# VectorE's gate products moved behind the feed-forward tiles in a fused attention and feed-forward kernel

### What is the reference?

```python
h = _layernorm(x) * (1 + ca) + sa
q, k, v, a, g = split(h @ w_in.T, 5)
q = q * rsqrt(mean(q * q) + RMS_EPS)              # over each head of 16 channels
a = clip(sigmoid(a + 2.0), 0.6, 0.9995)
u = tanh(k) * v
# memory: prefix = cumprod(a), acc = cumsum(u / max(prefix, 1e-6)), in chunks of 64 tokens
gate = sigmoid(g)
y = gate * (q * memory) + (1.0 - gate) * v
x = x + ga * (y @ w_out.T)
h = _layernorm(x) * (1 + cb) + sb
gate, up = split(h @ ternary_quant(w_gate_up).T, 2)
hid = silu(gate) * up
x = x + gb * (rms_norm(hid) @ ternary_quant(w_proj).T)
```

### What was edited?

The four gate products (`gate_half`, two for each channel half) and the product of the output weight with the gate (`gate_weights`) leave the tile loop of the feed-forward layer. They now stand behind the loop, in a new function `attend`, around the scaling of the query. The second half of the memory scan leaves `recurrence` and stands behind the product `hidden` of tile 0. TensorE's, ScalarE's and GpSimd's programs stay as they are. For batch 0 the order of operations is the same as before.

```diff
@@ in recurrence(b)
-                for h in range(NC):
-                    dve.wait_ge(v_at, b * V_AT + 4 * NC + h + 1)
-                    dve.tensor_tensor_scan(memory[:, h], decay[:, h], kv[:, h], 0.0, ALU.mult, ALU.add).then_inc(v_at, 1)
+                memory_scan(b, 0)
+
+            def memory_scan(b, h):
+                dve.wait_ge(v_at, b * V_AT + 4 * NC + h + 1)
+                dve.tensor_tensor_scan(memory[:, h], decay[:, h], kv[:, h], 0.0, ALU.mult, ALU.add).then_inc(v_at, 1)
@@ behind combine
+            def attend(b):
+                for h in range(NC):
+                    gate_half(b, h)
+                query_scale(b)
+                gate_weights(b)
+                combine(b)
@@ in ffn_tiles(f, b, following, first)
                     if m == 0 and b is not None:
+                        memory_scan(b, 1)
                         query_seed(b)
-                    if 1 <= m <= NC and b is not None:
-                        gate_half(b, m - 1)
-                    if m == GW_AT and b is not None:
-                        gate_weights(b)
@@ in step(b, f)
                 ffn_tiles(f, b, None if last else b + 1)
-                query_scale(b)
-                combine(b)
+                attend(b)
@@ for batch 0
             recurrence(0)
+            memory_scan(0, 1)
             query_seed(0)
@@ behind the first feed-forward layer
             ffn_tiles(0, 1, 2, first=True)
-            query_scale(1)
-            combine(1)
+            attend(1)
```

More of the change, by code:

```diff
@@ L229, in adaln_attention_ffn_kernel @@
         WIDEN_AT = 6
-        GW_AT = 4
         WU_AT, WP_AT, LN_AT = 2, 5, 2
```

### Where does the old version spend its time?

How to read it: one execution, slowest core, us unless ns; L and a number is a source line. 1 busy time by engine, 2 the same in 40 slices (tenths; PEclk the granted TensorE clock), 3 DMA queues, 4 the chain that set the end, 5 groups by cost and what they waited for, 6 DMA issues and landing times.

```text
span 443.7 us, 6876 instructions
## 1 busy us (share of the span) xinstructions
PE 390.8 (88%) x2309; PEld 242.0 (55%) x2309; DVE 377.1 (85%) x822; ACT 229.0 (52%) x367; POOL 111.5 (25%) x162
## 2 busy tenths in 40 slices
PE   2897357786999999999999999999999999989796
PEld 0543242442675568554955486538654775558355
DVE  3989999899987998889888988898889967996764
ACT  1688634653627652676247732765285527650540
POOL 1031813043040413133131413060506030412200
PEclk9899579898999999999999999999999999999999
DMA  7992020000010000100010001000100010000101
GB/s 277 371 301 95 0 95 2 1 0 0 1 35 15 0 1 1 47 0 0 0 47 0 0 0 47 0 0 0 47 0 0 0 44 7 0 1 0 49 0 48
DMA packets 13537, 17.02 MB, mean 38 GB/s; under 512 B 440, under 2 KB 12240, under 8 KB 13264
## 3 DMA queue, kind: packets, MB, share of 16 engines
q1 hardware_dynamic: 13520, 16.80, 11.1%
HBM read 12.59 MB, written 4.21 MB: 38 GB/s over the span
## 4 chain that ended last, share of the span: by engine, by line
PE 64%; DVE 24%; ACT 5%; issue 5%; DMA 1%; SPq 0%; DVEq 0%; ACTq 0%
PE ring L1075 18%; PE ring L1122 16%; PE rows L1145 11%; PE ring L1131 6%; PE ring L1105 6%; PE turn L1044 3%; DVE wraw L754 3%; PE rows L1085 2%; DVE hidden_all L761 2%; ACT hidden_all L497 2%; DVE gsum L828 1%; DMA recur<-in_L_attn_w_in_dram 1%; DVE stats L640 1%; DVE recur L712 1%; PE turn L1095 1%
## 5 line engine op out<-in xcount | busy, mean ns | idle before, releaser
L1122 PE MATMUL ring<-ffn_in,wguT 128*128 128x512 f16 x512 | 117.5, 382 | 14.9 <-DVE wraw L754 10.7
L1122 PEld LDWEIGHTS ring<-ffn_in,wguT 128*128 128x128 bf16 x512 | 48.9, 99 | 78.3 <-ACT wraw L491 12.7
L1075 PE MATMUL ring<-h_hi,win_hi 128*128 128x512 f16 x160 | 61.1, 382 | 1.0 <-DVE h_lo L671 0.9
L1075 PE MATMUL ring<-h_lo,win_hi 128*128 128x512 f16 x160 | 60.9, 381 | 0.0
L1075 PE MATMUL ring<-h_hi,win_lo 128*128 128x512 f16 x160 | 60.9, 381 | 0.0
L1145 PE MATMUL rows<-wprojT,hidden_all 128*128 128x256 bf16 x512 | 60.1, 273 | 0.7 <-DVE hidden_all L761 0.6
L491 ACT ACTIVATE wraw<-ring,now_f 128x512 f32<-128x512 f32 x64 | 43.9, 686 | 28.2 <-PE ring L1122 28.2
L754 DVE SCALAR_TENSOR_TENSOR wraw<-ring,now_f,wraw 128x512 f32<-128x512 f32 x64 | 47.5, 742 | 9.6 <-PE ring L1122 8.4
L1145 PEld LDWEIGHTS rows<-wprojT,hidden_all 128*128 128x128 f16 x512 | 49.3, 98 | 9.0 <-DVE hidden_all L761 3.5
L497 ACT ACTIVATE hidden_all<-wraw 128x512 f16<-128x512 f32 x64 | 40.0, 625 | 13.0 <-DVE wraw L754 13.0
L761 DVE TENSOR_TENSOR hidden_all<-wraw,hidden_all 128x512 f16<-128x512 f32 x64 | 44.8, 700 | 0.9
(11 more groups left out here) (172 smaller groups left out, 657.6 us busy)
## 6 DMA issues: line engine op xcount, KB each, us to landing
x_all<-in_L_attn_x_dram SPq DMA_DIRECT2D x8, 512.0 KB, 9.7
out_dram<-x_all SPq DMA_DIRECT2D x7, 512.0 KB, 2.9
wraw<-in_L_ffn_w_gate_up_dram SPq DMA_DIRECT2D x1, 2048.0 KB, 14.0
gates<-gate_rows_dram SPq DMA_DIRECT2D x2, 1024.0 KB, 5.7
ffn_in<-in_L_wmod_dram SPq DMA_DIRECT2D x3, 512.0 KB, 8.5
recur<-in_L_attn_w_in_dram SPq DMA_DIRECT2D x1, 1280.0 KB, 6.2
wraw<-in_L_ffn_w_proj_dram SPq DMA_DIRECT2D x1, 1024.0 KB, 15.8
out_dram<-x_all SPq DMA_DIRECT2D x2, 256.0 KB, 2.2
```

The source lines that it names most:

```text
L1075: mm = pe.matmul(ring[n % 4][:, :], w, r[:, h, :], start=(k == 0), stop=(k == 5))
L1122: mm = pe.matmul(ring[2 * ((m + 1) % 2) + which][:, :], wguT[:, h, at:at + P], r[:, h, :], start=(k == 0), stop=(k == 3))
```

### What were the times without the change?

| | |
|---|---|
| time, median of 3 runs | 447.7 us (446.62 to 448.32) |
| time of the profiled execution | 446.64 us |
| its span in the profile | 443.7 us |
| TensorE matmuls busy | 390.8 us (88%) |
| VectorE busy | 377.1 us (85%) |
| ScalarE busy | 229.0 us (52%) |
| GpSimd busy | 111.5 us (25%) |
| chain that ended last | PE 64%, DVE 24%, ACT 5%, issue 5% |

### What was predicted before the run?

TensorE was taken to set the pace in the steady loop. Losses of 15 and 3.3 us less gains of 6.2 and 3 us gave 9.1 us more, so 457 us, range 452 to 462, with a 0.91 chance of slower.

### Faster or slower?

The edit cost 1.7% of the run time.

The changed kernel takes 454.44 us (median of 6 runs, 453.88 to 457.93) against 447.4 us before (median of 6 runs, 445.85 to 448.32). The ratio is 1.0172, with a 95% interval of 1.0136 to 1.0208: it is slower, though the interval leaves open whether by 2% or more. The profiled execution took 454.33 us, 7.7 us more than that of before (446.64 us).

What follows compares the result with a forecast made beforehand.

Steps and rivals of the forecast that it cites:

- The waits inside the feed-forward layer would go: Feed-forward layers: TensorE's waits of 0.24 and 0.80 us for VectorE's hidden product go; 6 layers of 1.04 us give 6.2 us.
- The first layer would win about 3 us: First layer, limited by VectorE's own chain: two pairs of gate products at 1.33 us a pair and a little more.
- Moving the second scan would remove no wait: Second half of the memory scan: moving it removes no further wait, so no gain from it.
- TensorE would stop for 2.5 us before the turn in six batches, 15 us: Turn of the next tokens: four gate products, 2.66 us, ahead of the query scaling, with at most 0.2 us to spare.
- Nothing behind the turn would give this back: After the turn: the 15 us is not regained, as all later work follows TensorE.
- The last batch would be late by 3.3 us: Last batch's output projection: gate products and the weight product, about 0.6 us, delay it by 3.3 us.
- The warning that a fall would take the time over the range: Granted clock: a fall behind the new gaps would take the time over the range; not in the sum.
- The sum: Whole kernel: 15 + 3.3 - 6.2 - 3 = 9.1 us of loss, so 457 us.
- The other side: Before the turn: VectorE has room enough, TensorE does not wait, only gains remain, 438.5 us; chance of faster 0.04.

### Why was the prediction right, and where its terms were off?

The main cause of the measured outcome, 454.44 us against 447.4 us, is the place of the four gate products ahead of the scaling of the query. TensorE turns the next tokens only when that scaling is done, and before the change it got there 0.2 us after VectorE. Now VectorE comes 2.3 us late, in each of six batches. With the scaling put ahead of the gate products, and nothing else changed, the kernel took 439.44 us, a ratio of 0.9835 to the kernel before; with the gate products alone put back between the feed-forward tiles it took 447.06 us, a ratio of 0.9994.

- **The waits inside the feed-forward layer would go.** Right: from 105 us on, 9.2 us of waits for the product `hidden` became 0.3. The gain in the six later layers was put at 1.04 us a layer, 6.2 us in all, and it was 1.36 a layer, 8.2 us. This term was mis-sized, because the idle time was read from the ends of matmuls. A matmul of 512 columns is shown with 0.38 us, but in a dense stream one starts every 0.216 us (eight in a row are shown with 1.89 us, and (1.89 - 0.38) / 7 = 0.216), so its shown end lies some 0.16 us behind the time at which the next could start. Two waits of 0.24 and 0.80 us are then 0.40 and 0.96 us, 1.36 together. The Trainium skill, on its page "Perfetto Trace Analysis", section "Identifying the Most-Contended Engine", calls TensorE's busy share a poor measure of the distance to the roofline, because matmuls are pipelined. These traces show the pipelining, by the 0.38 and the 0.216 us.
- **The first layer would win about 3 us.** Right: 3.11 us (24.51 to 21.40), and 2.74 us (21.77) in the two other kernels that keep the gate products behind this layer. Not all of its waits went: one of 1.67 us for VectorE's ternary weights took the place of one of 2.61 us for the product `hidden`, and the 9.2 us leave out 1.5 us of such waits ahead of 105 us (0.38, 0.26 and 0.90), of which 1.2 us stayed (0.26 and 0.94).
- **Moving the second scan would remove no wait.** Right: with it moved and the gate products back, the period of the loop was 46.56 us, that of before.
- **TensorE would stop for 2.5 us before the turn in six batches, 15 us.** Right in its place, a little large: 2.3 us each, 14.0 us. The four products were priced at 2.66 us from a stretch in which GpSimd was at work too, where the second of a pair is shown with 0.80 us; behind the layer, with GpSimd idle, each is shown with 0.68 us and the four take 2.41 us. GpSimd's own busy time fell from 111.5 to 101.5 us. That the two engines slowed each other there was not tested.
- **Nothing behind the turn would give this back.** Right: from the turn to the output projection TensorE took 7.86 us before and 7.91 after. VectorE works through its queue in order, so the scaling can't pass the gate products. The Trainium skill states this on the page "TensorE: Matmul & The Clock Gate", section "Architectural detail: the array is 16× 32×32, not 1× 128×128" (VectorE's queue is strictly first in, first out), and the trace agrees: the scaling starts at 260.98 us, right behind the fourth gate product, though TensorE had spread the query scales by 256.54.
- **The last batch would be late by 3.3 us.** Its wait grew by 3.0 us, but this term missed 1.7 us: behind the wait of 3.87 us the granted clock fell from 1.00 to 0.50 and the output projection took 5.58 us instead of 3.89. The prediction had left a fall of the clock out of its sum, on the ground of one gap of 2.33 us that was followed by none. That was too little to go by: with the last batch alone in the old order, one execution had a fall behind that same gap, and the 64 matmuls there took 15.84 us instead of 14.15. The warning that a fall would take the time over the range did not hold either, as one came and cost 1.7 us, and 457 and 1.7 is still under 462. With the last batch alone in the old order the kernel took 451.11 us, 3.3 us less than with the whole change; its two losses of 3.0 and 1.7 us less the 1.4 us won inside its layer are 3.3 us too.
- **The sum.** A loss of 9.1 us was predicted; the terms as measured are 14.0 + 0.3 + 4.7 - 8.2 - 3.1 = 7.7 us in the two profiles (0.3 between turn and output projection, 4.7 in the last batch), and 7.0 us by the medians. 457 us was predicted and 454.44 us measured. The terms missed in both directions: the gain was larger than priced by 2 us, the wait smaller by 1 us, and the fall of the clock was not in it. That the total came so close is in part luck, as the fall that was left out made up for most of what the gain was underpriced by.
- **The other side** was a VectorE that had room enough before the turn, with 438.5 us. It had not. The kernel with the scaling put ahead of the gate products came near that price (439.44 us), but by another sum: its stages won 10.9 us in the layers (8.2 and 2.7), more than the 9.2 behind the price, and lost 4.7 us in the late last batch.

### What carries over to other kernels?

Work that is taken off one wait can land ahead of another: before moving it, look for the first result behind its new place that another engine waits for, and compare the time moved with the slack there (2.4 us moved, 0.2 us to spare). The remedy is the order, not the amount: the same work one place later, behind the result that is waited for, turned +1.7% into -1.7%. Measure a stop of TensorE from start to start of its stages, not by the idle time shown between matmuls.

### What did the hardware show that was not expected?

The granted clock fell behind waits of the same length in one execution and not in another. In the profile of the changed kernel none of the six waits of 2.1 to 2.2 us before the turn was followed by a fall, and the wait of 3.87 us was. With the last batch in the old order, two of the six were: the clock stood at 0.50 from 120 to 122 us, behind the first, and each fall cost 1.6 to 1.7 us. The gap of 2.33 us before the last batch's feed-forward layer stands in all five profiles, and this one alone shows a fall behind it. Why these and not the others is open. The fastest of that kernel's ten runs had a mean clock of 0.977 and took 449.14 us, the slowest had 0.959 and took 455.05 us. The Trainium skill, on the page "TensorE: Matmul & The Clock Gate", section "What's actually happening", knows two clock levels, 1.2 and 2.4 GHz, chosen by how busy TensorE has been, and says that the point of a change varies from run to run. These traces agree: the levels seen are 0.50 and 1.00, and the values between belong to rows of the view that hold both.

A fall can also cost nothing. In the first layer of the kernel with the scaling ahead of the gate products, the clock was at 0.50 from 100 to 102 us, behind waits of 1.72 and 0.26 us; in the changed kernel it stayed at 1.00 through that layer. From the first matmul on the ternary weights `hidden_all` to the query spread both took 14.29 us (97.57 to 111.86, and 98.40 to 112.69). What the slower matmuls took came off TensorE's idle time: waits of 0.94 and 1.67 us in the changed kernel, and one of 1.09 us in the other. VectorE set the pace in that stretch; it was busy for 1.92 of the 2 us at the lower clock.
